# The last steps of cross attention and the entry into the second mixture of experts: another order on every engine, four staging homes, weights by tanh

## The chip, the cores and the metric

One core of a Trainium2 chip runs the whole program. The metric is the device time of one execution in microseconds (us), the median of three runs. The engines are TensorE (PE; PEld is its weight load), VectorE (DVE), ScalarE (ACT), GpSimd (POOL) and SyncE (SP). Each works through its own list of instructions in order, and they meet by semaphores.

## The reference, cut to what matters

A decoder of two layers on 2048 tokens of 128 numbers, with a norm after each of six parts. The change lies where part five (cross attention with 16 heads) passes into part six, a mixture of seven routed experts of which each token takes two, and one shared expert that takes all.

```python
def _L1_ffn_ref(x, sg, su, sd, rg, ru, rd, wr, rb):
    H, I, E_ROUTED, TOP_K = (128, 352, 7, 2)
    def _expert(h, g, u, d):
        return jnp.einsum('...i,hi->...h', jax.nn.silu(h @ g.T) * (h @ u.T), d)
    shared_out = _expert(x, sg, su, sd)
    logits = x @ wr.T + rb
    probs = jax.nn.softmax(logits, axis=-1)
    scores, idx = jax.lax.top_k(probs, TOP_K)
    scores = scores / scores.sum(axis=-1, keepdims=True)
    w = jnp.sum(scores[..., None] * jax.nn.one_hot(idx, E_ROUTED, dtype=x.dtype), axis=-2)
    out = shared_out
    for e in range(E_ROUTED):
        out = out + w[..., e:e + 1] * _expert(x, rg[e], ru[e], rd[e])
    return out
...
x = _layernorm(x + _L1_xattn_ref(x, ctx_1024, ctx_1024, ...), axis=-1)
x = _layernorm(x + _L1_ffn_ref(x, L1_ffn_sg, ...), axis=-1)
```

With two experts chosen, the two weights of a token are a sigmoid of the gap between its two largest logits and one minus it.

## The kernel before, in words

All tokens stay on the chip: 16 tiles of 128 tokens in `x`, and turned in `xT`. A *group* is two tiles (numbers 0 to 7), a *chunk* four (0 to 3). The order on every engine is written by hand: a part of the program is a function on each engine, and nothing reorders it.

Cross attention `x1` runs in steps `i` from 0 to 12, on every engine. In step `i` the pair of tiles `e = i - 2` is scored; `turn_out`, `turn_norm` and `outputs` of pair `e - 1` follow, then the norm of group `e - 2`, and TensorE's turning of group `e - 3` (`xTr`). The norm has three pieces: `dve_ln_a` on DVE (sum, mean and variance), `ln` on POOL (`rstd`, the inverse root, L1791 and L1794), and `dve_ln_b` on DVE (`x`, L944).

In between, each chunk of normed tokens is routed. TensorE makes its logits (`start_stage`); DVE picks the two experts (`choose_two`, from L1176); TensorE counts how many tokens before went to each expert (`route`); DVE works out the rows and the weights (`slots`, L1203 to L1223); ScalarE copies the tokens into `stage` (`gaps`: the weights' exponential L1698, two copies L1703); and POOL scatters them with eight indirect DMAs into `xd` in main memory, sorted by expert (`scatter`, L1846). `stage` is one buffer, so a chunk waits there for the scatter of the chunk before it.

The mixture itself is 18 tiles of 512 rows with three *units* each, unit `j = 3n + c`. A unit on TensorE: gate and up products of cut `c` (six matmuls, L821), then, from two units before, the down product (three matmuls, L821). ScalarE makes the silu (L1731); DVE the product (L1381), its rounded high part (`CAST`, L1383) and the remainder (L1386), because each product is done in three passes with a high and a low part. Tiles 0, 1, 2 and 17 belong to the shared expert and read `xT`. Tiles 3 to 9 are the first 512 rows of each routed expert, tiles 10 to 16 what overflows. A routed tile `n` is loaded from `xd` by SP (`x_in`, L1977) and turned by TensorE in the tile before it (`turn_in`, L837). Weights are split into high and low parts in units 0 to 6, ScalarE the high part (`split_high`), DVE the low part (`split_low`, L1338 and L1341); `x_high` and `x_low` (L1349) split the tokens.

Which experts overflow is known only at run time. `share_out` on DVE (L1228 to L1245) works out a list of seven experts and seven blocks from the counts, and SP reads these fourteen numbers one by one before it goes on. What SP does in this part stands in one row: two loads of routed tiles, the fourteen numbers, two sets of weights, then the other loads of tiles.

```python
sp.wait_ge(S("ffn.scattered"), 16 * 2 * NP)
for e in range(2):
    x_in(e, xd_blocks[:, 4 * e, :])
sp.wait_ge(S("ffn.more"), 1)
experts = [sp.value_load(more[0:1, k:k + 1], min_val=0, max_val=R1) for k in range(MORE)]
blocks = [sp.value_load(more[0:1, MORE + k:MORE + k + 1], min_val=0, max_val=NBLOCK) for k in range(MORE)]
for k in range(2):
    weights_in(k, bass.ds(experts[k], 1))
for e in range(2, R1):
    x_in(e, xd_blocks[:, 4 * e, :])
```

`x_in(e)` fills one of two buffers, for tile `3 + e`; from the third on it waits until the tile before in that buffer is turned and its weights are read (`slots_taken`).

## Time and profile before

| what | value |
|---|---|
| time, median of 3 runs | 599.84 us (598.43 to 602.92) |
| profiled execution | 603.48 us, its span 601.7 us |
| mean granted TensorE clock of the profiled execution | 0.904 of 2.4 GHz |
| TensorE matmul busy | 477.8 us (79%), 4999 matmuls |
| DVE busy | 392.8 us (65%) |
| ScalarE busy | 272.8 us (45%) |
| GpSimd busy | 256.6 us (43%) |

The execution takes 1.78 us more than the span, which the profile measures from first to last instruction. The busy shares are means over six parts with different limits; the change touches only a stretch between some 380 and 460 us of the span, and there the queries by stretch and in order of time are to be read.

### The profile page before, as it was taken

Reading aid. Unit: us, or ns where it says so; the run is one execution under the profiler, and the core shown is the slowest. Engines: PE = TensorE matmul, PEld = TensorE weight load, DVE = VectorE, ACT = ScalarE, POOL = GpSimd, SP = SyncE. Lnnn points to the kernel's source line nnn. Section 1 sums busy time; section 2 is a strip of 40 time slices with the busy share of each in tenths; the row PEclk is TensorE's granted clock in tenths of the full one; section 3 lists DMA queues with packets and bytes.
Section 4 is the critical chain, followed back from the end, with each engine's and each line's share of the span. In section 5 each row is a group of like instructions: output and inputs, shape, how many; then the busy total and the mean of one; then the engine's idle time right before and its main releaser. Section 6 shows DMA issues by size and latency. Waiting matters only on the chain.

```text
span 601.7 us, 12924 instructions
## 1 busy us (share of the span) xinstructions
PE 477.8 (79%) x4999; PEld 311.7 (52%) x4999; DVE 392.8 (65%) x1109; ACT 272.8 (45%) x538; POOL 256.6 (43%) x312
## 2 busy tenths in 40 slices
PE   3977898994169999788768898854769999999882
PEld 1762344463149997334342444533547777666630
DVE  2577554589864784755655467657798778888612
ACT  1144656742111104745625666632734456556504
POOL 4511353133270202127448231455531477777723
PEclk9977999998568999899997999976779999999967
DMA  8991000048420001500000000010113123332141
GB/s 301 416 380 48 3 4 3 3 108 269 113 80 10 3 2 49 251 1 3 1 1 2 4 3 2 25 33 27 35 63 111 54 71 102 121 123 82 40 161 70
DMA packets 20222, 47.78 MB, mean 79 GB/s; under 512 B 5249, under 2 KB 9217, under 8 KB 19201
## 3 DMA queue, kind: packets, MB, share of 16 engines
q1 hardware_dynamic: 16576, 39.57, 19.4%
q0 software_dynamic: 3584, 7.38, 3.5%
q8 instruction: 40, 0.66, 0.4%
q14 instruction: 22, 0.17, 0.1%
HBM read 30.66 MB, written 16.14 MB: 78 GB/s over the span
## 4 chain that ended last, share of the span: by engine, by line
PE 51%; DVE 21%; ACT 10%; issue 6%; POOL 5%; DMA 4%; SPq 1%; POOLq 0%; ACTq 0%; DVEq 0%
PE big L821 10%; PE big L774 8%; ACT pool L1527 5%; PE big L573 4%; PE one L821 4%; PE big L554 3%; PE one L590 3%; DVE PT L1044 3%; POOL xd L1846 3%; PE one L491 2%; PE big L903 1%; DMA rows<-in_rows 1%; PE one L617 1%; PE big L540 1%; DVE w0r L1338 1%
## 5 line engine op out<-in xcount | busy, mean ns | idle before, releaser
L821 PE MATMUL big<-poolr 128*128 128x512 f32 (+1 forms) x216 | 74.0, 425 | 13.8 <-DVE poolr L1349 4.7
L1791 POOL TENSOR_SCALAR veps<-mv 128x2 f32<-128x2 f32 (+1 forms) x36 | 8.3, 231 | 169.9 <-DVE mv L937 158.6
L1856 POOL DMA_INDIRECT y<-qs,few x56 | 63.0, 1125 | 25.3 <-issue 12.8
L1037 DVE TENSOR_REDUCE mx<-big 128x16 f32<-128x1024 f32 x32 | 39.0, 1223 | 47.3 <-PE big L554 47.0
L1527 ACT ACTIVATE pool<-qs,constants 128x512 f32<-128x512 f32 x96 | 61.0, 710 | 1.5 <-DVE qs L1012 1.5
L1731 ACT ACTIVATE pool<-big 128x512 f32<-128x512 f32 (+1 forms) x54 | 32.2, 596 | 61.0 <-PE big L821 61.0
L573 PE MATMUL big<-pool 64*64 64x512 f32 x384 | 51.3, 608 | 8.9 <-ACT pool L1527 5.3
L1810 POOL TENSOR_SCALAR pool<-pool,constants 128x512 f32<-128x512 f32 x64 | 43.2, 697 | 30.3 <-PE big L554 29.7
L821 PEld LDWEIGHTS big<-poolr 128*128 128x128 f32 (+1 forms) x216 | 38.4, 190 | 26.8 <-issue 8.4
L1381 DVE TENSOR_TENSOR pool<-pool,big 128x512 f32<-128x512 f32 (+1 forms) x54 | 36.9, 683 | 19.9 <-ACT pool L1731 19.7
L1562 ACT ACTIVATE PT<-big 128x1024 f32<-128x1024 f32 x32 | 32.7, 1020 | 35.1 <-PE big L578 35.1
L1846 POOL DMA_INDIRECT xd<-rl,few x32 | 33.4, 1044 | 27.6 <-DVE rl L1223 19.3
L821 PE MATMUL big<-poolr,w0r 128*128 128x512 f32 (+1 forms) x108 | 44.4, 412 | 0.0
L1460 ACT ACTIVATE xT<-one 128x256 f32<-128x256 f32 (+1 forms) x32 | 13.7, 432 | 59.4 <-PE one L484 59.4
L821 PE MATMUL one<-poolr 128*128 128x512 f32 (+1 forms) x108 | 36.1, 416 | 0.8 <-DVE poolr L1386 0.8
L554 PE MATMUL big<-pool,qs 64*64 64x512 f32 x256 | 35.6, 638 | 0.0
L484 PE MATMUL one<-constants,x 128*128 128x128 f32 x80 | 17.5, 324 | 20.7 <-DVE x L944 8.3
L590 PE MATMUL one<-PT,vbd 128*32 128x64 f32 x1536 | 28.7, 221 | 3.0 <-DVE PT L1044 2.0
L1861 POOL TENSOR_TENSOR poolr<-pool,poolr 128x512 fp32r<-128x512 f32 x14 | 18.2, 1303 | 26.6 <-DVE poolr L1383 26.4
L590 PEld LDWEIGHTS one<-PT,vbd 128*32 128x32 f32 x1536 | 23.1, 110 | 10.8 <-issue 6.8
L1386 DVE TENSOR_TENSOR poolr<-pool,poolr 128x512 fp32r<-128x512 f32 (+1 forms) x40 | 27.8, 694 | 1.4
L1798 POOL TENSOR_SCALAR x<-s,mv,rstd 128x128 f32<-128x128 f32 x32 | 25.3, 800 | 1.7
(268 smaller groups left out, 1073.5 us busy)
## 6 DMA issues: line engine op xcount, KB each, us to landing
xd<-rl SPq DMA_DIRECT2D x1, 7540.0 KB, 36.1
w<-in_w_gu SPq DMA_DIRECT2D x1, 4416.0 KB, 20.5
PT<-xd SPq DMA_DIRECT2D x14, 260.0 KB, 3.1
pool<-in_w_down SPq DMA_DIRECT2D x2, 1536.0 KB, 9.3
w<-in_w_gu SPq DMA_DIRECT2D x1, 2816.0 KB, 9.7
vbd<-in_w_gu SPq DMA_DIRECT2D x7, 352.0 KB, 3.1
vbd<-y SPq DMA_DIRECT2D x4, 512.0 KB, 5.1
vbd<-in_w_gu SPq DMA_DIRECT2D x1, 1728.0 KB, 12.1
```

What stands on the lines that cost most here:

```text
L554: last = mm(o[part(u), bank(half)], qs[part(half), ch % 2, c:c + T], kx[L][ch % 2][part(half), :, c:c + T], start=L != "x0", stop=True, sk ...
L573: last = mm(o[part(u), bank(half)], k, qx[L][ch % 2][part(half), :, c:c + T], start=L != "x0", stop=lin, skip_group_check=True)
L590: last = mm(o[32 * j:32 * j + VW, col:col + T], vbd[:, r // G % 2, r % G, h, :], PT[:, r % 2, h, :], start=True, stop=True, skip_group_che ...
L774: last = mm(o[:, i * P:i * P + P], sT(b, j)[:, i * P:i * P + P], yp[:, n, c, :], start=i == 0 and n == 0 and c == 0, stop=n == 15 and c == ...
L821: last = mm(o, weights[a_], data[b_], start=start and i == 0, stop=stop and i == len(PASSES) - 1)
L1037: v.tensor_reduce(mx[:, r % 2, :], slot_of[L, "m", r][:].rearrange("p (h k) -> p h k", h=H), X, ALU.max)\
L1381: v.tensor_tensor(h_full[c][0:k], sil[j % 2][0:k, :], slot_of["ffn.gu", j][0:k, 512:1024], ALU.mult).then_inc(S("ffn.gu_read"), 1)
L1527: last = a(qx[L][ch % 2][:, m, :], qs[:, ch % 2, :], ACT.Copy, scale=cst["head_of"][:, m:m + 1])
L1562: a(PT[:, p % 2].rearrange("p h t -> p (h t)"), slot_of[L, "e", p][:], ACT.Exp, scale=float(DK) ** -0.5)\
L1810: last = g_.tensor_scalar(kx[L][ch % 2][:, m, :], kT[:, ch * CW:ch * CW + CW], cst["head_of"][:, m:m + 1], 1.0, ALU.mult, ALU.mult)
L1846: g_.indirect_dma_start(out=xd, out_offset=bass.IndirectOffsetOnAxis(ap=slot[:, r, n:n + 1], axis=0), in_=stage[:, i, r, :], in_offset=Non ...
L1856: g_.indirect_dma_start(out=y2, out_offset=bass.IndirectOffsetOnAxis(ap=dest[:, k, i:i + 1], axis=0), in_=yb[k % 2][:, i, :], in_offset=No ...
```

## The change

In the passage, four things are moved and three are made otherwise.

- POOL: a chunk's eight scatters are no longer shared between two steps. Chunk 0 is scattered in step `e` = 6 behind that step's norm, one tile of chunk 1 in step 8 behind the norm of group 6, the rest of it and all of chunks 2 and 3 behind the norm of group 7.
- The four chunks get three homes (`stages`): chunks 0 and 2 the old buffer, chunk 1 and chunk 3 pieces of `pool` that are free by then. `stage_free` says what each waits for.
- The weights are 0.5 + 0.5 tanh(gap / 2) in place of an exponential, a sum and a division: `gaps` on ScalarE reads four gaps per token row instead of 28 logits, and DVE's `slots` is shorter by two instructions. The gap is one more instruction in `choose_two` (`top`).
- The high part of the product in units 0 to 8 is rounded on ScalarE (`high_part`), not on DVE.
- TensorE turns group 6 and routes chunk 2 ahead of unit 0, turns group 7 behind it; unit 1 stands behind the logits of chunk 3, and its `route` ahead of unit 2. DVE and ScalarE follow: `choose_two` of chunk 3 stands ahead of everything of units 1 and 2.
- `share_out` is cut in two. The flags (`flag_over`) stay in unit 4; the list, which releases SP, stands at the end of unit 8, behind `x_low(3)`.
- `turn_in` of tile 3 moves on TensorE from unit 6 to unit 8.

On POOL, in steps 6 to 10 and behind them, stands before (`rstd` is a norm's last piece, `xd` takes the scatters, `s` is the sum ahead of a norm):

```order
L1794 TENSOR_TENSOR rstd<-veps,mhalf 128x2
L1846 DMA xd<-rl,few 14848x130 x4
L1825 TENSOR_TENSOR s<-x,rows 128x256
L1791 TENSOR_SCALAR veps<-mv 128x2
L1794 TENSOR_TENSOR rstd<-veps,mhalf 128x2
L1846 DMA xd<-rl,few 14848x130 x4
L1791 TENSOR_SCALAR veps<-mv 128x2
L1794 TENSOR_TENSOR rstd<-veps,mhalf 128x2
L1846 DMA xd<-rl,few 14848x130 x4
L1791 TENSOR_SCALAR veps<-mv 128x2
L1794 TENSOR_TENSOR rstd<-veps,mhalf 128x2
L1846 DMA xd<-rl,few 14848x130 x16
```

Behind it four scatters stood ahead of each of the last norms; now, on POOL at the same place, eight stand ahead of the norm of group 5, none ahead of group 6 and two ahead of group 7:

```order
L1918 DMA xd<-rl,few 14848x130 x8
L1890 TENSOR_TENSOR s<-x,rows 128x256
L1856 TENSOR_SCALAR veps<-mv 128x2
L1859 TENSOR_TENSOR rstd<-veps,mhalf 128x2
L1856 TENSOR_SCALAR veps<-mv 128x2
L1859 TENSOR_TENSOR rstd<-veps,mhalf 128x2
L1918 DMA xd<-pool,few 14848x130 x2
L1856 TENSOR_SCALAR veps<-mv 128x2
L1859 TENSOR_TENSOR rstd<-veps,mhalf 128x2
L1918 DMA xd<-pool,few 14848x130 x6
L1918 DMA xd<-rl,few 14848x130 x8
L1918 DMA xd<-pool,few 14848x130 x8
```

So 22 scatters now stand behind the last norm, where 16 stood.

On DVE, at unit 4, stands before (`constants<-one,constants` makes the flags, the ten rows to `1x7` the list; `poolr<-xT` is `x_low(2)`):

```order
L1381 TENSOR_TENSOR pool<-pool,big 128x512
L1383 CAST poolr<-pool 128x512
L1386 TENSOR_TENSOR poolr<-pool,poolr 128x512
L1228 TENSOR_TENSOR constants<-one,constants 1x21
L1232 SCALAR_TENSOR_TENSOR constants<-constants,zcol 1x21
L1233 TENSOR_TENSOR constants<-constants 1x21
L1238 TENSOR_TENSOR constants<-constants 1x147
```

and now, on DVE at unit 8, behind the low part of tile 3's tokens (`poolr<-one,poolr`):

```order
L1408 TENSOR_TENSOR pool<-pool,big 96x512
L1415 TENSOR_TENSOR poolr<-pool,poolr 96x512
L1379 TENSOR_TENSOR poolr<-one,poolr 128x512
L1259 SCALAR_TENSOR_TENSOR constants<-constants,zcol 1x21
L1260 TENSOR_TENSOR constants<-constants 1x21
L1265 TENSOR_TENSOR constants<-constants 1x147
```

The list has gone behind four more units and behind the first routed tile's tokens; the `CAST` is gone from the row.

On ScalarE, from the last turning of group 7 (`xT<-one`), stands before (`few` is the weights' exponential, `rl` the staging):

```order
L1460 ACTIVATE xT<-one 128x256
L1731 ACTIVATE pool<-big 128x512
L1692 ACTIVATE poolr<-xT 128x512
L1675 ACTIVATE poolr<-w 128x704
L1677 ACTIVATE poolr<-w 128x384
L1698 ACT_TABLE_LOAD
L1698 ACTIVATE few<-few 128x4x7
L1703 ACTIVATE rl<-x 128x4x128 x2
L1731 ACT_TABLE_LOAD
L1731 ACTIVATE pool<-big 96x512
```

and now, on ScalarE from the same place (`poolr<-pool` is the rounding that DVE did):

```order
L1502 ACTIVATE xT<-one 128x256
L1727 ACTIVATE poolr<-w 128x704
L1729 ACTIVATE poolr<-w 128x384
L1788 ACTIVATE poolr<-pool 128x512
L1750 ACTIVATE few<-few 128x4
L1754 ACTIVATE pool<-x 128x4x128 x2
L1781 ACTIVATE pool<-big 128x512
```

Two table loads have gone from the row, a rounding has come in.

The diff, cut to its core:

```diff
+        stage_b, stage_c = (pv(a, G * 2 * ROW).rearrange("p (n r c) -> p n r c", n=G, r=2) for a in (16640, 5312))
+        stages = [stage_a, stage_b, stage_a, stage_c]
...
-        EARLY = {"PE": {8: (0,), 9: (1,), 10: (2,)}, "ACT": {9: (0,), 10: (1,)}, "DVE": {9: (0,), 10: (1,)}}
+        def stage_free(eng, g):
+            if g == 1:
+                eng.wait_ge(S("x.m_psum"), NP * XORD["x1"] + NP)
+                eng.wait_ge(S("attn.e_psum"), pairs_done("x1", 11))
+            elif g == 2:
+                eng.wait_ge(S("ffn.scattered"), 16 * 2 * G)
+            elif g == 3:
+                eng.wait_ge(S("attn.e_psum"), pairs_done("x1", NP - 1))
...
@@ TensorE, attention @@
-                        for j in EARLY["PE"].get(e, ()):
-                            unit(j)
+                        if e == NQ:
+                            xTr(L, NQ - 2)
+                            route(NC - 2)
+                            unit(0)
+                            xTr(L, NQ - 1)
+                        elif e == NQ + 2:
+                            unit(1)
+                            route(NC - 1)
+                            unit(2)
...
@@ TensorE, unit @@
-                if c == 0 and n + 1 in ROUTED_AT:
+                if c == (2 if n in first_ones else 0) and n + 1 in ROUTED_AT:
                     turn_in(n + 1)
...
@@ DVE, attention @@
+                        if e == NQ:
+                            x_low(0)
+                        elif e == NQ + 1:
+                            product(0)
+                        elif e == NQ + 2:
+                            low_part(0)
+                            product(1)
+                            slots(NC - 1)
+                            split_low(1)
+                            x_low(1)
+                            split_low(2)
+                            low_part(1)
...
@@ DVE, choose_two @@
-                v.tensor_tensor(wn1[:, t, 0:R1], lg1[:, :, 0:R1], m81[:, :, 0:1].to_broadcast([P, G, R1]), ALU.subtract).then_inc(S("ffn.gap"), 1)
+                v.tensor_tensor(gap[:, t], m81[:, :, 1], m81[:, :, 0], ALU.subtract).then_inc(S("ffn.gap"), 1)
+                v.tensor_tensor(top[g % 2], lg1[:, :, 0:R1], m81[:, :, 0:1].to_broadcast([P, G, R1]), ALU.is_equal)
...
@@ DVE, slots @@
+                stage_free(dve, g)
+                v.tensor_copy(stages[g][:, :, :, D + 1], cst["dest"].rearrange("p (n r) -> p n r", r=2)[:, t, :])
+                link(v.tensor_tensor(second, row1, rowmax.unsqueeze(2).to_broadcast([P, G, R1]), ALU.is_equal))
+                link(v.tensor_tensor(second, second, top[g % 2], ALU.mult))
+                link(v.tensor_reduce(side, second, X, ALU.add))
+                link(v.tensor_scalar(side, side, -1.0, 0.5, ALU.mult, ALU.add))
+                dve.wait_ge(S("ffn.bent"), g + 1)
+                link(v.tensor_tensor(lean, bent[:, t], side, ALU.mult))
+                v.tensor_scalar(stages[g][:, :, 1, D], lean, 0.5, None, ALU.add)
+                v.tensor_scalar(stages[g][:, :, 0, D], lean, -1.0, 0.5, ALU.mult, ALU.add).then_inc(S("ffn.slots"), 1)
...
@@ DVE, unit @@
+                product(j)
                 if n in first_ones:
                     for q in splits_at(n)[c:c + 1]:
                         split_low(q)
+                    if c == 1 and n + 1 in first_ones:
+                        x_low(n + 1)
+                    low_part(j)
+                    if j == 4:
+                        flag_over()
+                    if c == 2 and n + 1 not in first_ones:
+                        x_low(n + 1)
+                        share_out()
...
@@ ScalarE, attention @@
+                        elif e == NQ + 1:
+                            silu(0)
+                        elif e == NQ + 2:
+                            split_high(1)
+                            high_part(0)
+                            gaps(NC - 1)
+                            silu(1)
+                            x_high(1)
+                            split_high(2)
+                            high_part(1)
...
@@ ScalarE, gaps @@
-                a(wn1[:, t, 0:R1], wn1[:, t, 0:R1], ACT.Exp).then_inc(S("ffn.exp"), 1)
+                a(bent[:, t], gap[:, t], ACT.Tanh, scale=0.5).then_inc(S("ffn.bent"), 1)
                 act.wait_ge(S("ln.x_ready"), LN0["x1"] + 2 * g + 2)
-                if g >= 1:
-                    act.wait_ge(S("ffn.scattered"), 16 * 2 * G * g)
+                stage_free(act, g)
...
@@ ScalarE, new @@
+            def high_part(j):
+                c = j % 3
+                k = CUTS[c][1]
+                act.wait_ge(S("ffn.gu_read"), j + 1)
+                a(hp[c][0:k, 0, :], h_full[c][0:k], ACT.Copy).then_inc(S("ffn.h_high"), 1)
...
@@ POOL, attention @@
-                    if L == "x1" and "ffn" in SEQ and 5 <= e <= 10:
-                        scatter((e - 5) // 2, ((0, 1), (2, 3))[(e - 5) % 2])
+                        if e == 6:
+                            scatter(0, range(G))
+                        elif e == NQ:
+                            scatter(1, range(1))
+                        elif e == NQ + 1:
+                            scatter(1, range(1, G))
+                        elif e == NQ + 2:
+                            scatter(2, range(G))
```

## Rows read from the trace of the kernel before

**Rows 1.** Length; busy PE, PEld, DVE, ACT, POOL (count); granted clock, DMA share, GB/s.

```profile
440.00:450.00 10.00, 5.69 (x20) 4.38 (x21) 9.52 (x24) 2.73 (x6) 2.51 (x3) 0.66 0.23 74
...
460.00:480.00 20.00, 20.00 (x101) 16.11 (x100) 16.92 (x37) 8.76 (x18) 6.69 (x6) 1.00 0.16 51
```

**Rows 2.** The chain that ended last, in order of time: start us, us, what.

```profile
410.16 2.90 PE big L821 x6
...
442.11 2.33 DMA xd<-rl,few
...
444.53 2.64 DMA PT<-xd
...
454.17 1.64 PE big L821 x6
...
457.39 1.40 PE big L821 x6
```

**Rows 3.** Timeline of TensorE: the turning of tile 5.

```profile
462.78 0.60 PE L837 MATMUL one<-constants,PT 128*128 128x128 f32 x4
```

**Rows 4.** Timeline of SyncE's queue, 443 to 458.

```profile
444.53 1.11 SPq L1977 DMA_DIRECT2D PT<-xd  x2
...
453.81 0.37 SPq L1983 DMA_DIRECT2D vbd<-in_w_gu  x1
...
455.40 0.33 SPq L1984 DMA_DIRECT2D vbd<-in_w_down  x1
...
456.67 0.34 SPq L1977 DMA_DIRECT2D PT<-xd  x1
```

**Rows 5.** SyncE's reading of numbers: ns min/median/max, first and last start.

```profile
L1991 SPq TENSOR_LOAD <-constants x7: 261/268/477, 445.7 to 449.3; - x7
```

**Rows 6.** DMA issues by line, 456 to 458: KB each, us to landing.

```profile
PT<-xd SPq DMA_DIRECT2D x1, 260.0 KB, 4.3
```

**Rows 7.** Timeline of DVE: first and last instruction of the list.

```profile
440.88 0.19 DVE L1232 TENSOR_TENSOR_SCAN constants<-constants,zcol 1x21 f32<-1x21 f32 x1
...
443.37 0.16 DVE L1245 TENSOR_SCALAR constants<-constants 1x7 uint32<-1x7 f32 x1
```

**Rows 8.** Timeline of POOL: scatters of chunk 2.

```profile
417.01 1.07 POOL L1846 DMA_INDIRECT xd<-rl,few  x1 [4.70 <-DVE rl L1223]
...
418.39 1.47 POOL L1846 DMA_INDIRECT xd<-rl,few  x1 [0.31 <-issue]
...
427.16 0.96 POOL L1846 DMA_INDIRECT xd<-rl,few  x1 [0.30 <-issue]
```

**Rows 9.** Timeline of DVE, and TensorE's last logits: choices, a subtraction, group 7.

```profile
406.52 0.18 DVE L1176 TENSOR_TENSOR few<-one,rows 128x28 f32<-128x28 f32 x1
...
409.37 0.69 DVE L1349 TENSOR_TENSOR poolr<-xT,poolr 128x512 fp32r<-128x512 f32 x1
...
418.34 0.69 DVE L1386 TENSOR_TENSOR poolr<-pool,poolr 128x512 fp32r<-128x512 f32 x1
...
420.22 0.60 DVE L944 TENSOR_SCALAR x<-s,mv,rstd 128x128 f32<-128x128 f32 x2
...
422.04 1.87 PE L515 MATMUL one<-weights,xT 128*128 128x7 f32 x8 [0.47 <-ACT xT L1460]
...
426.40 0.18 DVE L1176 TENSOR_TENSOR few<-one,rows 128x28 f32<-128x28 f32 x1
```

**Rows 10.** DVE groups by line and shape, 380 to 455.

```profile
L1338 DVE TENSOR_TENSOR w0r<-w,poolr 128x704 fp32r<-128x704 f32 x8 | 7.1, 884 | 0.0
...
L1341 DVE TENSOR_TENSOR w0r<-w,poolr 128x384 fp32r<-128x384 f32 x8 | 4.4, 550 | 0.0
...
L1381 DVE TENSOR_TENSOR pool<-pool,big 128x512 f32<-128x512 f32 x6 | 4.1, 683 | 2.5 <-ACT pool L1731 2.5
...
L1383 DVE CAST poolr<-pool 128x512 fp32r<-128x512 f32 x6 | 3.1, 513 | 0.2
```

**Rows 11.** Timeline of ScalarE: one of two table loads.

```profile
424.10 1.28 ACT L1698 ACT_TABLE_LOAD   x1
```

90 lines of the change are left out of this document (42 added, 48 removed).

## The prediction

> **What bounds the kernel now.** I read the busy time by stretch first. From 460 to 480 TensorE is busy for all of its 20 us at the full clock; from 440 to 450 it works 5.7 of 10 at a mean clock of 0.66, while DVE works 9.5 [rows 1]. So behind some 455 the program is bound by TensorE, one unit behind another, and whatever holds the first routed units moves the end one for one. Ahead of that the passage is a chain over all engines, and the chain that ended last shows it: the last scatter, from its issue at 442.11 to its landing, the load of the first routed tile (2.64), then the gate and up products of unit 9 at 454.17 [rows 2].
>
> Next I read SP, which issues all loads of routed tiles, because the change moves what SP waits for. SP issues `x_in(0)` and `x_in(1)` until 445.64 and its first weights at 453.81; in the 8.2 between stand the fourteen numbers, read one by one, the first seven from 445.7 on [rows 4, 5]. Its four issues of weights end at 455.73; `x_in(2)`, the load of tile 5, goes out at 456.67 [rows 4] and lands 4.3 later, beside the weights [rows 6], at 460.97. TensorE turns tile 5 at 462.78 [rows 3]. There are 1.8 of slack on that load now, and DVE had the list ready at 443.53 [rows 7], before SP could read it.
>
> **The change part by part.** All moments of the changed kernel below are estimates: I walked down the four lists with the instructions' own durations from the trace.
>
> *Norms ahead of scatters, and group 7.* Up to unit 0 the gain is small. The norm of group 4 comes some 4 us earlier, but DVE then meets ScalarE's high part of weights, which comes when it came, and keeps 2.0; eight scatters in a row now stand ahead of group 5's norm and cost 0.9 of that; group 6 has none ahead of it. `choose_two` of chunk 2 starts at 403.7 instead of 406.52 [rows 9], unit 0 at 408.0 instead of 410.16 [rows 2], and POOL is through with its last norm at 409.4. The large gain is behind it: DVE's `x` of group 7 stood at 420.22, behind unit 0's product and weights [rows 9]; now it follows `slots` of chunk 2 at 410.7. Product, turning and copy, then the logits (1.87 at half clock [rows 9]) bring `choose_two` of chunk 3 to 414.1 instead of 426.40 [rows 9]: 12.3 earlier.
>
> *Table loads, tanh, `slots`, homes.* Two loads of 1.28 leave ScalarE [rows 11]. They are part of the 12.3 and of what follows, since ScalarE has slack then and DVE is late; I cost them at nothing more. `slots` has two small instructions fewer, `choose_two` one more, 0.2 or less each (the size of those in [rows 7]): under 0.3 a chunk. The homes take away ScalarE's wait for the scatters of the chunk before; with DVE the later one, nothing more either. If ScalarE ran late, these would be worth at most 2.6.
>
> *DVE from 414.1 to `x_low(3)`.* `choose_two` 2.85 (406.52 to 409.37 [rows 9]) and 0.1 for its new instruction; `slots`, 14 of 0.17, 2.4; nine remainders of 0.69 [rows 9], 6.2; eight products of 0.68, 5.5; seven weight splits of 0.88 + 0.55 less 0.07 of overlap, 9.5 [rows 10]; three `x_low` of 0.69, 2.1; 0.8 for `shared_in` and the flags. That is 29.4; some fifteen hand-overs of 0.1 make it 30.9 and the end 445.0. The nine rounded parts of 0.51 [rows 10] are no longer in it: 4.6 gained, of which ScalarE pays as much, beside DVE.
>
> *POOL from 409.6 to `x_low(3)`.* 22 scatters stand behind the last norm, with nothing between. Those of chunk 2 started 1.45 apart, (427.16 - 417.01) / 7 [rows 8]; one without disturbance takes 0.96 and 0.30 of issue. I take 1.40, nearer to the first, since DVE is as busy: 21 steps are 29.4, the last starts at 439.0 and has landed at 441.3, 2.33 later; `x_in(0)` takes 2.64 and 0.1 [rows 2]: 444.1. Turning tile 3 takes 0.6 to 1.1 (0.60 in [rows 3] at full clock), `x_high(3)` 0.6, `x_low(3)` 0.69: 446.3. This chain is the later one by 1.3. So unit 9's products start at 446.4, 7.7 earlier than the 454.17 of now.
>
> *`share_out` behind `x_low(3)`, and SP.* This takes the gain back. The list takes 2.65 (440.88 to 443.53 [rows 7]): it is ready at 449.0, 5.4 later than now, and SP, which had waited for scatters until 445.64, starts to read 3.4 later. Fourteen numbers, 8.2: 457.2. Weights, 1.9: 459.1. `x_in(2)` lands 4.3 later [rows 4 to 6] and with 0.2 of hand-overs TensorE turns tile 5 at 463.6. It would need tile 5 after four gate and up products and three down products, 8.6 behind unit 9's start (462.78 - 454.17): at 455.0. It stands still for 8.6, and the turning comes 0.8 later than now. Nothing else is behind the waiting instruction on TensorE that could go ahead: the down product of unit 10 and all that follows are queued there; DVE's `x_low(5)` and with it unit 15 wait for it. Behind tile 5 SP is as far ahead as now.
>
> *The clock.* The six matmuls of a unit took 2.90 at 410.16, after little work, and 1.40 at 457.39 [rows 2]. After a stop of 8.6 TensorE starts at the lower level. Turning, a down product and the next six, 2.7 at the full clock, would take 5.4; between 0 and 2.7 are lost, and I take 1.9, nearer to the upper end, because 440 to 450 with a stop in it had 0.66 [rows 1].
>
> **Sum.** 0.8 + 1.9 = 2.7 later. Against the profiled execution's own 603.48 that is 606.2; it lies 3.6 above the median of the runs, so against 599.84 the time is **602.5**: no change that a measurement of this kernel tells from none, for which I take 1%, 6 us.
>
> **The rivals.**
> *The list doesn't hold it.* If the load of tile 5 were early enough, the whole gain at unit 9 stays: 599.84 - 7.7 = 592.1. For it: everything up to unit 9. Against it: 8.2 and 4.3 on SP are measured, and the list would have to be ready at 440, which 22 scatters behind the norm don't allow. 0.07.
>
> *Casts off DVE free the scatters.* The longest step in chunk 2 is the one at 418.39, 1.47, and it starts in a subtraction of two tiles, not in a cast [rows 8, 9]. If the casts were what slows a scatter, each would take 1.27, POOL would be through 2.7 earlier, DVE's 445.0 would decide and the end be 1.3 earlier than the forecast: 601.2. 0.10. The Trainium skill, SBUF — State Buffer (SBUF: two separate sides), has this rule: a float32 copy within SBUF on DVE keeps GpSimd from writing the descriptors of a DMA that it issues. The trace doesn't bear it out here; the same section's other clause, on DVE instructions with two inputs in SBUF, fits the row better.
>
> *Subtractions slow the scatters (slower).* This is the opposite. POOL's 22 scatters lie beside DVE's remainders and splits, which leave hardly a gap. If each took the 1.47 of 418.39 and 0.30 [rows 8], a step would be 1.77, 21 of them 7.8 longer, and the list, SP and tile 5 as much later: 602.5 + 7.8 = 610.3. From 1.56 a step on, it costs over 1%. Against it: of eight scatters beside a busy DVE the mean was 1.45. 0.09.
>
> *Half clock through the shared units.* TensorE would work 2.1 of every 3.3 us in units 1 to 8; if the lower level stays, a unit takes 2.9 + 1.4 = 4.3, more than DVE's. Counted from unit 3 at 422.6, unit 8 ends at 448.2, the list comes at 453.3: 4.3 later, 606.8. For it: 410.16, 440 to 450 [rows 1, 2]. Against it: so much work in a row should raise the level again. 0.13.
>
> **How the numbers follow.** Forecast 0.59, the rivals 0.07, 0.10, 0.09 and 0.13, 0.02 for what I don't see. The forecast's own bounds: the list at 447.5 to 451, the landing 2.6 [rows 2] to 5, the clock 0 to 2.7 make 597 to 607. The range takes in the casts and most of the half clock and leaves out the full gain and the slowed scatters: 596.5 to 608. Over 1% faster is the first rival, 0.07; over 1% slower are the slowed scatters, more than half of the half clock and a tail of the forecast, 0.19; within 1% 0.74.
>
> **What would show it.** In the changed profile: `choose_two` of chunk 3 near 414; one table load in the passage; 22 scatters without a wait; unit 9 near 446; the list's last instruction near 449; weights of SP 8.2 behind it; TensorE idle before the turning of tile 5, released by the load, and that turning near 463.6; then half clock for a few us. If TensorE doesn't wait there, the forecast is wrong by the whole gain; if the list comes later than 452, by the scatters or the clock.

## The result and the profile after

The changed kernel takes 607.05 us, the median of four runs (605.44 to 610.20), beside 600.79 for the kernel before in the same comparison (598.43 to 602.92): a ratio of 1.0106, with a 95% interval of 1.0060 to 1.0152. The profiled execution took 610.20, with a span of 608.4, and is the longest of the four. The time lies inside the range of the forecast, and 4.55 above its 602.5. Whether the loss is over or under 1% the interval leaves open; its middle lies just over 1%, where the forecast put a chance of 0.19.

The chain that ended last, after, in order of time (start us, us, what), answers to [rows 2]. Of the 22 scatters behind the last norm the last is issued at 440.92; behind it stand the load of tile 3, its turning on TensorE, and then not a unit, as before, but another load: that of tile 5.

```profile
440.92 2.32 DMA xd<-pool,few
...
443.30 2.75 DMA PT<-xd
...
446.10 1.13 PE one L856 x4
...
461.33 5.07 DMA PT<-xd
...
466.44 1.11 PE one L856 x4
```

DVE's timeline after, from unit 8's remainder over `x_low(3)` to the first and the last instruction of the list, answers to [rows 7]. The bracket is the idle time ahead of an instruction and what ended it. DVE stands idle for 7.41, and the list waits with it, though nothing that it needs is missing then: the flags (L1252) were there at 431.03.

```profile
430.87 0.16 DVE L1252 TENSOR_TENSOR constants<-one,constants 1x21 f32<-1x21 f32 x1
...
439.84 0.69 DVE L1415 TENSOR_TENSOR poolr<-pool,poolr 96x512 fp32r<-96x512 f32 x1 [0.70 <-ACT poolr L1788]
447.94 0.69 DVE L1379 TENSOR_TENSOR poolr<-one,poolr 128x512 fp32r<-128x512 f32 x1 [7.41 <-ACT poolr L1744]
448.55 0.18 DVE L1259 TENSOR_TENSOR_SCAN constants<-constants,zcol 1x21 f32<-1x21 f32 x1
...
451.03 0.16 DVE L1272 TENSOR_SCALAR constants<-constants 1x7 uint32<-1x7 f32 x1
```

SyncE's queue after answers to [rows 4]: the first loads of tiles, the first and last issue of weights, and the next loads of tiles. From the list's end at 451.19 the fourteen numbers take SyncE 8.1, the weights 2.0, and `x_in(2)` goes out at 461.33.

```profile
443.30 1.11 SPq L2049 DMA_DIRECT2D PT<-xd  x2
459.31 0.37 SPq L2055 DMA_DIRECT2D vbd<-in_w_gu  x1
...
460.90 0.33 SPq L2056 DMA_DIRECT2D vbd<-in_w_down  x1
461.33 0.85 SPq L2049 DMA_DIRECT2D PT<-xd  x2
```

TensorE's timeline after has the turnings of tiles 3, 4, 5 and 6 and answers to [rows 3]; the row at 448.73 is the start of unit 9. Two stops stand there, 9.14 for the scatters and 7.10 for tile 5. Tile 5 is turned at 466.44, where it was at 462.78 in [rows 3].

```profile
446.10 1.12 PE L856 MATMUL one<-constants,PT 128*128 128x128 f32 x4 [9.14 <-DMA PT<-xd]
...
448.73 1.19 PE L840 MATMUL big<-poolr 128*128 128x512 f32 x2 [0.24 <-issue]
...
451.43 1.05 PE L856 MATMUL one<-constants,PT 128*128 128x128 f32 x4
...
466.44 1.11 PE L856 MATMUL one<-constants,PT 128*128 128x128 f32 x4 [7.10 <-DMA PT<-xd]
...
475.20 0.60 PE L856 MATMUL one<-constants,PT 128*128 128x128 f32 x4
```

The stretches after (columns as in [rows 1]) show both stops and their price in clock: from 464 to 468 TensorE has 0.50 of its clock, the lower level, from 468 to 472 a mean of 0.78.

```profile
440.00:450.00 10.00, 3.66 (x10) 2.69 (x11) 2.42 (x8) 1.09 (x2) 1.57 (x2) 0.50 0.24 72
...
460.00:464.00 4.00, 0.00 (x0) 0.00 (x0) 1.47 (x3) 0.00 (x0) 1.26 (x1) 0.87 0.83 261
464.00:468.00 4.00, 1.56 (x6) 1.46 (x7) 0.00 (x0) 0.35 (x1) 0.00 (x0) 0.50 0.41 151
468.00:472.00 4.00, 4.00 (x17) 3.21 (x17) 0.84 (x2) 0.85 (x2) 0.00 (x0) 0.78 0.00 0
```

Three rows of three engines' timelines answer to [rows 2], [rows 9] and [rows 11]: unit 0 on TensorE, the only table load of the passage on ScalarE, and DVE's choice for chunk 3, 13.56 earlier than in [rows 9].

```profile
406.50 1.19 PE L840 MATMUL big<-poolr 128*128 128x512 f32 x2
```

```profile
406.67 1.28 ACT L1781 ACT_TABLE_LOAD   x1
```

```profile
412.84 0.19 DVE L1202 TENSOR_TENSOR few<-one,rows 128x28 f32<-128x28 f32 x1 [2.08 <-PE one L526]
```

GpSimd's timeline after, behind the norm of group 7, answers to [rows 8]: of 22 scatters these are the first, the four longest and the last. Eighteen take 0.96 to 1.36; four take 2.16 to 2.25. The step is (440.92 - 408.34) / 21 = 1.55.

```profile
408.34 1.07 POOL L1918 DMA_INDIRECT xd<-pool,few  x1 [0.20 <-issue]
...
422.90 2.17 POOL L1918 DMA_INDIRECT xd<-rl,few  x1 [0.30 <-issue]
425.37 2.16 POOL L1918 DMA_INDIRECT xd<-rl,few  x1 [0.30 <-issue]
...
432.09 2.25 POOL L1918 DMA_INDIRECT xd<-pool,few  x1 [0.31 <-issue]
434.64 2.17 POOL L1918 DMA_INDIRECT xd<-pool,few  x1 [0.30 <-issue]
...
440.92 0.96 POOL L1918 DMA_INDIRECT xd<-pool,few  x1 [0.31 <-issue]
```

### The profile page after: what moved, and what is told of

Read it like the earlier page. It is cut to its first block, busy times and chain, and to the rows that moved or that the text cites. A ratio compares the mean times of both kernels' runs of the same rounds, so it can differ in the third digit from the quotient of the medians.

```text
span 608.4 us, 12918 instructions
## 1 busy us (share of the span) xinstructions
PE 476.8 (78%) x4999; PEld 310.2 (51%) x4999; DVE 386.8 (64%) x1096; ACT 275.5 (45%) x545; POOL 260.6 (43%) x312
## 4 chain that ended last, share of the span: by engine, by line
PE 49%; DVE 19%; ACT 11%; POOL 7%; issue 6%; DMA 5%; SPq 2%; POOLq 0%; ACTq 0%; DVEq 0%
PE big L840 8%; PE big L793 7%; ACT pool L1569 6%; POOL xd L1918 5%; PE big L584 4%; PE big L565 4%; PE one L840 3%; PE one L601 3%; DVE PT L1062 2%; PE one L502 2%; PE big L921 2%; DMA rows<-in_rows 1%; DVE stats L952 1%; PE big L551 1%; DMA PT<-xd 1%
## 5 line engine op out<-in xcount | busy, mean ns | idle before, releaser
L495 PE MATMUL one<-constants,x 128*128 128x128 f32 x80 | 16.1, 301 | 18.1 <-POOL x L1863 7.5
L1956 POOL DMA_INDIRECT pool<-xw,few x16 | 15.6, 972 | 20.5 <-DVE few L1284 15.9
```

## The experiments

Two theories were left to tell apart. One is that of the prediction: the late list holds SyncE, SyncE holds `x_in(2)`, and this takes back a gain that the passage has made. The other is that the passage itself lost, because it now waits for scatters that come late or are slow. Twelve kernels ran, each compared with the kernel before on the same chip.

The executions come to the passage at moments up to 4.6 us apart (the norm of group 5 starts its `rstd` at 391.00 to 395.58), so I count from that instruction. The table is worked out from the timelines of each trace: start of an instruction less the start of that `rstd`, in us; "list" is the start of the list's last instruction. The last columns are each run's median and its ratio to the kernel before, with the 95% interval. The kernel before had medians of 601.14 to 602.76 beside the twelve, so times of different rows are best compared by the ratios.

| kernel | scatters behind norm 7 (over 2 us) | last scatter | turning of tile 3 | `x_low(3)` | list | turning of tile 5 | us | ratio |
|---|---|---|---|---|---|---|---|---|
| before | 16 (0) | 46.94 | 52.04 | 58.22 | 48.20 | 67.61 | 600.79 | 1 |
| after | 22 (4) | 45.89 | 51.07 | 52.91 | 56.00 | 71.41 | 607.05 | 1.0106 [1.0060, 1.0152] |
| list_early | 22 (4) | 45.95 | 51.35 | 53.20 | 48.05 | 64.38 | 599.64 | 0.9971 [0.9939, 1.0003] |
| rows_first | 22 (4) | 45.91 | 51.12 | 52.96 | 56.06 | 64.22 | 598.41 | 0.9938 [0.9905, 0.9970] |
| two_in_gap | 20 (4) | 43.33 | 48.52 | 50.36 | 53.45 | 68.22 | 606.20 | 1.0087 [1.0057, 1.0117] |
| before_late | 16 (2) | 48.69 | 55.20 | 62.45 | 65.54 | 81.05 | 618.01 | 1.0276 [1.0233, 1.0319] |
| casts_back | 22 (2) | 45.39 | 50.50 | 52.35 | 55.44 | 62.37 | 597.71 | 0.9935 [0.9906, 0.9964] |
| copy_splits | 22 (0) | 41.85 | 47.03 | 48.87 | 51.97 | 58.86 | 592.56 | 0.9875 [0.9836, 0.9913] |
| late_splits | 22 (0) | 41.35 | 46.89 | 49.44 | 52.52 | 60.85 | 595.02 | 0.9906 [0.9882, 0.9929] |
| gap_late | 20 (0) | 38.67 | 44.35 | 49.29 | 52.37 | 60.66 | 596.34 | 0.9928 [0.9904, 0.9953] |
| scatters_before | 16 (3) | 40.67 | 47.12 | 49.04 | 52.12 | 58.42 | 592.50 | 0.9849 [0.9797, 0.9902] |
| exp_weights | 22 (4) | 46.56 | 51.68 | 53.53 | 56.62 | 64.51 | 599.00 | 0.9942 [0.9905, 0.9980] |
| spread | 20 (0) | 38.72 | 44.50 | 46.34 | 49.43 | 57.53 | 591.39 | 0.9839 [0.9783, 0.9894] |
| three_and_spread | 18 (0) | 37.10 | 42.20 | 45.16 | 48.24 | 54.58 | 588.99 | 0.9798 [0.9752, 0.9844] |

### list_early: the list ahead of `x_low(3)`

```diff
                     if c == 2 and n + 1 not in first_ones:
-                        x_low(n + 1)
                         share_out()
+                        x_low(n + 1)
```

> The changed kernel with one swap: in unit 8 VectorE makes the list of further tiles ahead of x_low(3), inside its 7.41 us of idle time from 440.53, and no longer behind it. Theory (the list holds SyncE, SyncE holds x_in(2)): list ready by 443.2, SyncE reads from 444.4 to 452.5, weights to 454.6, x_in(2) issued there and landed 4.3 to 5.1 later, 459 to 459.7, when TensorE comes to turn_in(5) at 459.34. The 7.10 us stall shrinks to under 0.5, the half clock behind it (1.64) goes too: 8.2 us less than the changed kernel's 607.05, so about 598.8, a little below the kernel before (600.79). Rival 1 (the list is not what holds x_in(2); the transfers themselves were late): the stall stays at 7 us and the time at 607. Rival 2 (the stall only changes place, into turn_in(6) behind the weights): turn_in(6) still at 475, time 605 to 607.

599.64, 0.8 above the forecast of the theory. TensorE's timeline has the turning of tile 5 without a wait, at the full clock's 0.60:

```profile
459.69 0.60 PE L856 MATMUL one<-constants,PT 128*128 128x128 f32 x4
```

Counted from the norm, everything up to `x_low(3)` stands within 0.3 of the changed kernel; the list is 7.95 earlier (56.00 - 48.05), and tile 5 is turned 7.03 earlier (71.41 - 64.38). One swap of two calls gives back the whole loss. That the stall moves on into the next tile (rival 2) did not happen.

### rows_first: `x_in(2)` and `x_in(3)` ahead of the reads

```diff
+                for e in range(2, 4):
+                    x_in(e, xd_blocks[:, 4 * e, :])
                 sp.wait_ge(S("ffn.more"), 1)
...
-                for e in range(2, R1):
+                for e in range(4, R1):
                     x_in(e, xd_blocks[:, 4 * e, :])
```

> The changed kernel with SyncE's order changed alone: x_in(2) and x_in(3) are issued ahead of the 14 reads of the list and of the first weights; the list stays where the change put it, behind x_low(3). Theory (it is the order on SyncE's queue that costs, not the list's time as such): x_in(2) goes out when slots_taken(3) is done, near 451.3, lands by 455, turn_in(5) has no wait at 459.34; x_in(3) goes out near 458.5. The reads then take 458.5 to 466.7, the weights to 469, x_in(4) lands by 473.5 with TensorE at turn_in(7) near 473.6. 7.1 + 1.64 = 8.7 us less than the changed kernel: about 598.3. Rival (x_in(2) is late because of the transfer, 5.07 us, or because of the weights on the same rings): a stall of 2 us or more stays at turn_in(5) or comes at turn_in(7), time 601 to 606.

598.41, as forecast. SyncE issues `x_in(2)` at 452.03, where the changed kernel had 461.33:

```profile
452.03 7.07 SPq L2049 DMA_DIRECT2D PT<-xd  x2
```

The list is as late as in the changed kernel (56.06), and tile 5 is turned 7.19 earlier than there (71.41 - 64.22). So it is neither the list's moment alone nor the transfer: what costs is that loads which need nothing of the list stand behind it in SyncE's queue.

### before_late: that one part of the change, put into the kernel before

```diff
                 if j == 4:
-                    share_out()
+                    flag_over()
                 if n in first_ones:
                     if c == 1:
                         x_low(n + 1)
+                        if n + 1 not in first_ones:
+                            share_out()
```

> The kernel before with one part of the change alone: the list of further tiles (not the comparison that makes the flags) moves from unit 4 to behind x_low(3) in unit 7. Theory: x_low(3) ends at 454.07 there, the list is ready at 456.7, SyncE reads it until 464.9, the weights go out until 466.8, x_in(2) lands 4.3 to 5.1 later at 471.1 to 471.9 where TensorE was at turn_in(5) at 462.78: a stall of 8.3 to 9.1 us and 1.6 to 1.9 us of half clock behind it, 10 to 11 us more than the kernel before: 611 to 612 against 600.79. Rival (the late list costs only in the changed kernel, because of its earlier start, or something else behind the change makes the stall): 601 to 603.

618.01: the direction of the theory, and 6 to 7 us more than it forecast. The turning of tile 5 waits for its load:

```profile
473.01 1.12 PE L837 MATMUL one<-constants,PT 128*128 128x128 f32 x4 [7.93 <-DMA PT<-xd]
```

It is 13.44 later than before (81.05 - 67.61). Of what is over the forecast, 4.23 came from a side that I had not priced: where the list had stood beside GpSimd's last scatters, subtractions stand now, and two of these scatters take 2.71 and 2.28. The last starts 1.75 later (48.69 - 46.94) and takes 1.28 longer than the 1.00 of before, and `x_low(3)`, with it the list, comes 4.23 later (62.45 - 58.22).

### two_in_gap: two scatters more ahead of norm 7

```diff
                         elif e == NQ:
-                            scatter(1, range(1))
+                            scatter(1, range(2))
                         elif e == NQ + 1:
-                            scatter(1, range(1, G))
+                            scatter(1, range(2, G))
```

> The changed kernel with four scatters of chunk 1 in place of two between norms 6 and 7 on GpSimd, where the trace has 3.73 us of idle time (403.40 to 407.12), so that 20 and not 22 scatters stand behind norm 7. Theory (tile 3 starts when the last scatter has landed): the last scatter starts 2 x 1.26 = 2.5 us earlier at 438.4, x_in(0), turn_in(3) and unit 9 come 2.5 earlier, and with them the list behind x_low(3) and the whole late chain: the stall at turn_in(5) keeps its length, and the time falls by 2.5 from the changed kernel's, 607.05 to 604.5. Rival 1 (scatters are slowed by what lies beside them, so that as many of them take 2.2 us at another place): the gain lies anywhere from 0 to 3.7. Rival 2 (VectorE or ScalarE sets the start of tile 3): no change, 607.

The trace has the 2.5 of the theory, the time only part of it. The last scatter comes 2.56 earlier than in the changed kernel (45.89 - 43.33), the turning of tile 3 2.55, `x_low(3)` 2.55, tile 5 3.19 (71.41 - 68.22). The medians are 606.20 and 607.05, and the intervals of the two ratios overlap: by the time alone this run tells nothing. By the trace, tile 3 waits for the last scatter and for nothing else.

### casts_back: rounding on VectorE again

The kernel of rows_first with this in VectorE's `low_part`, and ScalarE's `high_part` left empty:

```diff
+                if j // 3 in first_ones:
+                    dve.wait_ge(S("ffn.gu_read"), j + 1)
+                    v.tensor_copy(hp[c][0:k, 0, :], h_full[c][0:k]).then_inc(S("ffn.h_high"), 1)
                 dve.wait_ge(S("ffn.h_high"), j + 1)
```

> The kernel of rows_first (x_in(2) and x_in(3) ahead of the reads, 598.4) with the rounding of units 0 to 8 back on VectorE, between product and low part; ScalarE's copies are gone. VectorE has some 9 x 0.5 = 4.5 us more work between 410 and 440 and 7.4 us of idle time behind it. Theory A (the scatters on GpSimd are slowed by VectorE's unbroken work, whatever that work is, and rounding on ScalarE does not free them): the same number of 2.2 us scatters or more, 4 to 6 of 22; unit 9 and the time stay within 1.5 us of rows_first, 597 to 600. Theory B (the rival of the prediction: casts on VectorE are what holds the scatters, so with the casts back they get slower still): step of the scatters over 1.65 instead of 1.55, last scatter over 2 us later, 600.5 or more. Theory C (casts are breaks between the subtractions in which a scatter gets through): no scatter over 1.6, step 1.35, tile 3 up to 4 us earlier, 594 to 596.

597.71 beside 598.41: theory A by the time, though not by its count of four slow scatters or more. The last scatter moves by 0.52 (45.91 - 45.39), two scatters are over 2 us instead of four, with two of 1.56 and 1.66 beside them. So moving the rounding to ScalarE neither freed the scatters nor hurt: its 4 us of VectorE's time are covered by the idle time ahead of `x_low(3)`, which falls to 3.86.

### copy_splits and late_splits: the weights' subtractions

copy_splits is rows_first with a copy in place of the subtraction for routed experts 2 to 7, so that the low halves of these weights are left out. late_splits leaves nothing out and moves the subtractions of experts 3 to 7 behind unit 8's low part:

```diff
-                    for q in splits_at(n)[c:c + 1]:
-                        split_low(q)
...
                     if c == 2 and n + 1 not in first_ones:
+                        for q in range(3, R1):
+                            split_low(q)
                         x_low(n + 1)
                         share_out()
+                        split_low(R1)
```

> The kernel of rows_first with the low halves of the weights of routed experts 2 to 7 made by a copy (one SBUF operand) in place of a subtraction (two): the low halves of these weights are left out, all other work stays in its place. Theory (it is VectorE's subtractions with two operands in SBUF that hold the scatters to 2.2 us): the four scatters of 2.16 to 2.25 us fall to 1.0 to 1.5, step 1.55 to 1.3, last scatter some 5 us earlier (436), turn_in(3) at 441 to 442 and the time 593 to 594. Rival 1 (any unbroken work of VectorE does it): four slow scatters stay, 597 to 599. Rival 2 (ScalarE's or the write's own state): the slow ones stay at the same ordinal, 13th, 14th, 18th and 19th of the chip's 24 behind norm 6.

> The kernel of rows_first with nothing left out, where VectorE's subtractions for the low halves of experts 3 to 7 (ten instructions, 5 x 1.43 us) move from units 2 to 6 to behind unit 8's low part, into the 7.4 us in which VectorE waits for tile 3. Theory (these subtractions beside the scatters make four of them 1.2 us longer each): scatter step 1.55 to 1.3, last scatter at 436 instead of 441.5, turn_in(3) 4 to 5 us earlier near 442; VectorE comes to x_low(3) at 443 to 444, in time: 593.5 to 595. Rival 1 (the scatters stay slow): turn_in(3) unchanged, 598.4, or 1 to 2 us worse where the moved subtractions delay x_low(3). Rival 2 (units are not ready earlier, so the end of unit 8 plus 5.7 us of subtractions sets x_low(3)): 446 to 447 for x_low(3), 596 to 598.

592.56 and 595.02, both within 0.5 of the theories' ranges. In both no scatter is over 1.4, the step is 1.36 and 1.34 (1.55 in rows_first), and the last scatter is 4.06 and 4.56 earlier (45.91 - 41.85, 45.91 - 41.35). One row each, of the same scatters as grouped by GpSimd's line and source (min/median/max in ns), in rows_first, then in late_splits:

```profile
L1918 POOL DMA_INDIRECT xd<-pool,few x14: 955/962/2242, 408.9 to 441.5; - x14
```

```profile
L1919 POOL DMA_INDIRECT xd<-pool,few x14: 954/958/1381, 406.9 to 435.0; - x14
```

That the weights' subtractions hold the scatters is shown: late_splits changes only where they stand. Whether it is their second operand in SBUF is not, since the copies are also shorter (558 and 346 ns in place of 884 and 550) and leave VectorE short of work.

### gap_late: the three together

rows_first, two_in_gap and late_splits in one kernel.

> rows_first, two_in_gap and late_splits together, nothing left out: x_in(2) and x_in(3) ahead of the reads, four scatters of chunk 1 between norms 6 and 7, the subtractions of experts 3 to 7 behind unit 8. Theory (the three gains add as long as TensorE idles before tile 3): another 2.5 us less than late_splits, 591 to 592.5, ratio to the kernel before 0.984 to 0.987. Rival (VectorE, with 5.7 us of subtractions ahead of x_low(3), becomes the last to be ready): no gain over late_splits, 593.5 to 595.

596.34: no gain over late_splits, as the rival had it, though 1.3 above its range. The last scatter is 2.68 earlier than in late_splits, the turning of tile 3 2.54, and `x_low(3)` only 0.15 (49.44 - 49.29). VectorE's timeline shows why: it follows the subtractions without a break, 4.94 behind the turning (49.29 - 44.35).

```profile
442.84 0.55 DVE L1368 TENSOR_TENSOR w0r<-w,poolr 128x384 fp32r<-128x384 f32 x1
443.31 0.68 DVE L1379 TENSOR_TENSOR poolr<-one,poolr 128x512 fp32r<-128x512 f32 x1
```

### scatters_before: norms not ahead of scatters

rows_first with the scatters where the kernel before has them:

```diff
-                        if e == 6:
-                            scatter(0, range(G))
-                        elif e == NQ:
-                            scatter(1, range(1))
-                        elif e == NQ + 1:
-                            scatter(1, range(1, G))
-                        elif e == NQ + 2:
-                            scatter(2, range(G))
+                        if 5 <= e <= 10:
+                            scatter((e - 5) // 2, ((0, 1), (2, 3))[(e - 5) % 2])
```

> The kernel of rows_first (598.4) with one part of the change undone: the scatters of chunks 0 to 2 stand again in pairs of tokens' tiles behind the norms of steps 5 to 10, so that four scatters (5.1 us) come between norm 5 and norm 6 and four between norm 6 and norm 7, and 16 in place of 22 behind norm 7. Slots of chunk 1 are ready at 398.6, so norm 6 moves from 399.9 to about 403.9 and norm 7 from 407.1 to about 411. Theory (behind the norms it is the scatters that set tile 3, so their early start pays more than the units' early start): unit 0 comes 3.5 to 4 us later, but the last scatter starts at 411.9 + 15 x 1.45 = 433.7 and not at 441.5; VectorE is done with unit 8 at 444.5 and is then the last, x_low(3) at 444.5 in place of 448.5: 594 to 596. Rival (the passage is as late as its first unit): all of it 3.5 to 4 us later, 602 to 602.5.

592.50, less than the theory gave. Norm 7 is 3.55 later than in rows_first (15.94 - 12.39, `rstd` of group 7 less that of group 5), as forecast; the last scatter is 5.24 earlier (45.91 - 40.67), `x_low(3)` 3.92 (52.96 - 49.04), tile 5 5.80 (64.22 - 58.42). The 1.9 between the last two goes with the clock: TensorE stands idle for 1.57 instead of 9.16 ahead of the turning of tile 3, and keeps its full clock (1.00 granted from 436 on).

```profile
439.94 0.66 PE L856 MATMUL one<-constants,PT 128*128 128x128 f32 x4 [1.57 <-DMA PT<-xd]
```

So the change's first part, the norms ahead of the scatters, makes unit 9 later here, not earlier. This holds for rows_first, where the weights' subtractions stand beside the scatters; with the subtractions apart, as in spread, the old place of the scatters was not run.

### exp_weights: what tanh is worth

rows_first with `ACT.Exp` in place of `ACT.Tanh` in `gaps`; the two experts' weights are then not the reference's.

> The kernel of rows_first with exp in place of tanh for the weights of the two experts; the weights are then not the reference's, everything else is in its place. Theory: ScalarE loads its tables for chunk 3 twice more, 2 x 1.28 us between unit 0's and unit 1's silu, units 1 to 8 come 2 to 2.6 us later, and all of it is covered since tile 3 waits for the scatters (VectorE idles 7.4 us ahead of x_low(3)): 598 to 599. Rival (chunk 3's slots come too late for the scatters, or the units' delay reaches tile 3): 600.5 or more.

599.00 beside 598.41, and the intervals lie on each other. ScalarE loads tables three times instead of once between 400 and 420; `x_low(3)` is 0.57 later (53.53 - 52.96), since two scatters more lie beside subtractions for longer (1.50 and 1.57 in place of 1.22 and 1.10). The two loads, 2.56, are covered almost wholly.

### spread and three_and_spread

spread is rows_first and two_in_gap with VectorE's subtractions of experts 3 to 7 apart from one another: one behind unit 8's low part, one behind `slots_taken(3)`, three behind the third units of tiles 4 to 6. three_and_spread puts two scatters more ahead of norm 7 and none of these subtractions ahead of `x_low(3)`:

```diff
+                        elif e == NQ - 1:
+                            scatter(1, range(1))
                         elif e == NQ:
-                            scatter(1, range(1))
+                            scatter(1, range(1, 3))
                         elif e == NQ + 1:
-                            scatter(1, range(1, G))
+                            scatter(1, range(3, G))
...
+                if c == 2 and n in range(2, 7):
+                    split_low(n + 1)
```

> rows_first and two_in_gap with the subtractions of experts 3 to 7 spread so that VectorE is not the last before tile 3: expert 3 behind unit 8's low part, expert 4 behind slots_taken(3), experts 5, 6 and 7 behind the third units of tiles 4, 5 and 6. Theory (in gap_late x_low(3) followed its neighbour on VectorE without a break, at 443.31, while turn_in(3) stood at 438.37, so four of its five subtractions cost 3 to 4 us there): x_low(3) at about 441, 2.3 us or more earlier than in gap_late at the same start; tiles 4 to 6 have 1.4 us of room per tile on VectorE for the 1.43 us of an expert: 592 to 593.5. Rival (VectorE has no such room, tiles 4 to 6 take 8.0 in place of 7.1 us as tiles 10 to 16 do): 2.7 us go again, 594.5 to 596.

> The kernel of spread with two scatters more ahead of norm 7 (two behind norm 5, four behind norm 6, 18 in place of 20 behind norm 7) and no subtraction between unit 8's low part and x_low(3): experts 3 to 7 behind slots_taken(3) and behind the third units of tiles 3 to 6. Theory (TensorE still idled 3.40 us for the last scatter ahead of turn_in(3) in spread, and x_low(3) stood behind expert 3's subtractions): norm 7 no later, the last scatter 2.5 us earlier than in spread against norm 5, turn_in(3) with at most 1 us of idle time, x_low(3) 1.5 to 2.5 us earlier: 589 to 590, ratio to the kernel before 0.980 to 0.982. Rival 1 (norm 6 or norm 7 is held by the two scatters ahead of it, as in scatters_before): units 1 to 2 us later, 591 to 592. Rival 2 (tiles 3 to 6 have no room for the subtractions on VectorE): 592 or more.

591.39 and 588.99, both as forecast or 0.6 better, and both faster than either kernel: 1.6% and 2.0% less than the kernel before. Which of the two is faster their intervals leave open. In the second TensorE has 0.20 of idle time ahead of the turning of tile 3, and the full clock on both sides of it.

```profile
435.35 0.66 PE L856 MATMUL one<-constants,PT 128*128 128x128 f32 x4 [0.20 <-DMA PT<-xd]
```

```profile
430.00:440.00 10.00, 6.90 (x33) 4.72 (x32) 6.76 (x14) 6.48 (x12) 0.95 (x1) 1.00 0.23 68
440.00:450.00 10.00, 10.00 (x54) 8.02 (x53) 9.66 (x25) 3.87 (x7) 1.28 (x1) 1.00 0.21 55
```

## Why the prediction was right, and where its sizes were off

**The mechanism.** It held, step by step: a chain up to unit 9 that is earlier than before (`x_low(3)` by 5.31, 58.22 - 52.91), the list behind `x_low(3)`, SyncE's reads behind the list, `x_in(2)` behind the reads and weights, TensorE idle ahead of tile 5, half clock behind it. list_early and rows_first each take away one link, and the loss goes with it; before_late puts the link alone into the kernel before, and the loss comes.

**The number, and luck in it.** Of the 4.55, 0.95 is the base: with a fourth run the kernel before has 600.79 and not 599.84. On the profiled executions, from which the sum was made, the error is 4.0 (610.20 - 606.2): 2.84 at the turning of tile 5, less 0.26 of clock, and some 1.3 at the end of the program, all three told below. The list (451.19) and the landing (5.07) both came just outside the forecast's own bounds. These bounds ended at 607, and their upper ends added to 602.5 give only 606.0; the range went on to 608 for the half clock through the shared units, which did not come. So the mechanism was right, and that the time lies in the range is in part luck.

**Up to the last norm.** Right within 1.5: unit 0 at 406.50 (forecast 408.0), `choose_two` of chunk 3 at 412.84 (414.1), one table load. exp_weights bears out, in the kernel of rows_first, the price of nothing that I gave the table loads.

**VectorE up to `x_low(3)`.** It was free at 440.53, and I had it busy until 445.0 with `x_low(3)` included: 3.8 too late without the 0.69 of that one. 1.3 of this are the earlier choice. The rest is mostly that I added up whole durations, where on VectorE the next instruction starts before the one ahead has ended: behind a remainder of 0.69 at 437.26 it starts 0.61 later, behind a split of 0.88 0.80 later. The hand-overs came nearly as put, 1.40 for 1.5: two waits of 0.70 for ScalarE's rounding, one of them in the row at 439.84. Since VectorE was not the last to be ready, this changed nothing.

**The scatters' step.** This is the term that was mis-sized most: 1.55 and not 1.40, 3.2 over 21 steps. The last scatter was issued 1.92 after the 439.0 of the forecast although the first was over a microsecond earlier than forecast. I had eight scatters of chunk 2 to go by [rows 8], and took less than their mean of 1.45 (the longest of them was in truth that at 423.97, 1.48, and it too begins beside a subtraction); the 22 lie beside all the weight subtractions. The rival with the slow scatters had the right cause and too large a size (1.77); at its own border, 1.56, it put a loss of 1%, and that is what came. The rival of the casts named the wrong instruction, which casts_back shows.

**Unit 9, the list, SyncE.** The turning and the rounding of tile 3 at half clock took 2.5 from 446.10 to 448.63 where I had 2.2 from 444.1. The list was ready at 451.19 instead of 449.0; its length (2.64), the reads (8.1) and the weights (2.0) were as forecast.

**The landing of `x_in(2)`.** 5.07 instead of 4.3, beside weights in both; 0.77 of error. The turning of tile 5 thus came at 466.44 and not at 463.6: 1.92 of the 2.84 are the scatters, 0.77 the landing, 0.15 the rest. Against before it is 3.66 later, where the forecast had 0.8.

**The gain at unit 9.** The prediction put TensorE at the turning of tile 5 8.6 behind the start of unit 9, as before. Unit 9 started at 448.73, 5.4 earlier than the 454.17 of before and not 7.7, and TensorE came to tile 5 only 10.6 behind it, at 459.34 (466.44 - 7.10). The stop of 9.14 for the scatters is followed by the lower level too, 0.50 from 444 to 452, and I had put a price on the stop for tile 5 alone. As long as tile 5's load came last, these 2.0 cost nothing. But the first rival, with its whole gain of 7.7 and 592.1, counted on them: where the load is early, list_early has 599.64 and rows_first 598.41.

**The clock.** Tile 6 is turned 5.30 later than before (475.20 and 469.90), so the lower level cost 1.64 where I took 1.9. The rival with half clock through the shared units fell: the granted clock was 0.57 from 410 to 420, but 0.83 in the ten us behind it and 1.00 from 430 to 436, and TensorE was through with unit 8 at 436.96 (446.10 - 9.14), ahead of the last scatters.

**What stays open.** In the profiled execution another 1.3 goes at the end: the last sixteen matmuls take 10.12, in the row of the chain after, and 8.85 in that of before.

```profile
586.64 10.12 PE big L921 x16
```

```profile
581.25 8.85 PE big L903 x16
```

two_in_gap has 10.04 there, eight others 8.69 to 8.85, before_late 8.76 in spite of its stall, and three_and_spread 7.15, so that 1.7 of its gain in the profiled execution may be this and not the passage. It is the clock: 0.70 was granted in that stretch in the changed kernel, 0.81 before and 1.00 in three_and_spread. What brings it I cannot say; it isn't in the forecast's sum, and since the other three runs of the changed kernel are 2.7 to 4.8 us shorter than the profiled one, it need not be in all of them. And no run took back the homes of the chunks or the later turning of tile 3 by themselves: that the homes are worth nothing more is not shown, and the turning has no price at all.

**What the prediction did not see.** It took "norms ahead of scatters" as a gain because the units begin earlier, and did work out that POOL's scatters become the later chain "by 1.3", but not that fewer of them behind norm 7 would then be worth more than an earlier unit 0. scatters_before shows it for the kernel of rows_first: 3.55 later at norm 7, 3.92 earlier at `x_low(3)`.

## What to carry to other kernels

Before you move an instruction, list every engine that waits for its result and what stands in that engine's queue behind the wait: here a list of numbers for later tiles held loads that needed none of them, and putting two loads ahead of the wait gave back more (8.64, 607.05 - 598.41) than the whole change had lost (6.26). Where several chains meet in one place, an earlier start of one that is not the last gives nothing, and may take room from the one that is: count what remains of each behind the point that moves. Where a long run of one engine's instructions slows short pieces of another's beside it, see whether the run can stand elsewhere: late_splits moves ten subtractions and brings tile 5 3.37 forward (64.22 - 60.85).

## What the runs showed of the hardware that was not expected

**Scatters beside subtractions.** An indirect DMA issued by GpSimd takes it 0.96 us when undisturbed, and 2.16 to 2.71 for some that lie beside VectorE's runs of weight subtractions. The lengths repeat: the same four of 22 are slow in the changed kernel, in list_early, rows_first and exp_weights, at 2.16 to 2.25. The Trainium skill, SBUF — State Buffer (SBUF: two separate sides), says that a VectorE instruction with two inputs in SBUF and a GpSimd instruction that reads SBUF shut each other out for a whole instruction. The runs agree with it in this: with the subtractions moved away (late_splits) or made copies (copy_splits), none is over 1.4. Whether the issue of a scatter is such an instruction no run shows; and a slow scatter is some 1.2 longer, more than one subtraction of 0.88, so that by this account more than one must have gone ahead of it. The same section says that a float32 copy within SBUF on VectorE keeps GpSimd from writing descriptors; here, beside copies from float32 to a rounded float32, little of it is seen: with twelve of them (0.56 and 0.35 on average) in place of the subtractions the longest scatter took 1.33, and late_splits, without them, has one of 1.38; casts_back, with nine more on VectorE, has two slow scatters and not more than four.

**Stops of TensorE and the clock.** Behind stops of 9.14 us (the changed kernel), 5.63 (copy_splits), 3.40 (spread) and 3.29 (gap_late) the turning of tile 3 took 1.11 to 1.12, at the lower level; behind 1.57 (scatters_before) and 0.20 (three_and_spread) it took 0.66, with 1.00 granted behind it. How long the lower level then lasts does not go by the length of the stop: the turning of tile 4 took 1.05 behind 9.14, 3.40 and 3.29, but 0.60, the full clock's value, behind 5.63.
